# Five of sixteen scan products on GpSimd, and TensorE's side work in other slots

**Trace summary.** How to read it: one execution, slowest core, us unless ns; L and a number is a source line. 1 busy time by engine, 2 the same in 40 slices (tenths; PEclk the granted TensorE clock), 3 DMA queues, 4 the chain that set the end, 5 groups by cost and what they waited for, 6 DMA issues and landing times. The chain is left out here.

```text
span 7037.8 us, 111965 instructions
## 1 busy us (share of the span) xinstructions
PE 6376.1 (91%) x31868; PEld 2837.4 (40%) x31868; DVE 5611.8 (80%) x8107; ACT 4038.5 (57%) x6177; POOL 3339.4 (47%) x3035
## 2 busy tenths in 40 slices
PE   7887988888888888888799999999999998999999
PEld 3333444444444444444333333333333333333333
DVE  3338999999999999999688887878888884666666
ACT  4446666666666666665156656655666665545444
POOL 2117888888888888888332222313222211111111
PEclk9998999999999999999699999999999999999999
DMA  6615565555555555555210101011010100000000
GB/s 110 88 39 187 203 204 198 198 197 196 196 200 196 199 197 199 198 202 181 49 24 11 25 10 24 16 23 21 14 25 9 24 5 18 19 18 18 18 18 14
DMA packets 383656, 667.32 MB, mean 95 GB/s; under 512 B 251747, under 2 KB 261675, under 8 KB 382859
## 3 DMA queue, kind: packets, MB, share of 16 engines
q1 hardware_dynamic: 375442, 642.85, 29.8%
q0 software_dynamic: 3840, 12.85, 1.2%
q10 hardware_dynamic: 3768, 4.56, 0.3%
HBM read 591.38 MB, written 38.85 MB: 90 GB/s over the span
## 5 line engine op out<-in xcount | busy, mean ns | idle before, releaser
L1694 ACT ACTIVATE at_E<-at_ST 128x512 f32<-128x512 f32 (+3 forms) x2944 | 1402.9, 551 | 928.3 <-PE at_ST L1526 924.6
L1027 POOL TENSOR_TENSOR mb_hc<-mb_hs,mb_cs 128x785 f32<-128x785 f32 x1024 | 1744.9, 1714 | 372.1 <-DVE mb_hs L962 338.6
L1825 DVE TENSOR_REDUCE at_pm<-at_MX 128x1 f32<-128x512 f32 (+2 forms) x2688 | 1622.3, 651 | 251.8 <-PE at_MX L1504 206.1
L726 PE MATMUL mb_PY<-mb_hc,mb_ident 128*128 128x512 f32 (+1 forms) x4096 | 1520.3, 507 | 0.0
L962 DVE TENSOR_TENSOR_SCAN mb_hs<-mb_dA,mb_carry,mb_PB 128x785 f32<-128x785 f32 x576 | 1065.5, 1850 | 90.7 <-DVE mb_PB L946 31.0
L1504 PE MATMUL at_MX<-at_KS,at_QS 96*128 96x512 bf16 (+2 forms) x2688 | 1031.9, 388 | 51.6 <-DVE at_pm L1825 41.9
L726 PEld LDWEIGHTS mb_PY<-mb_hc,mb_ident 128*128 128x128 f32 x4096 | 758.8, 197 | 626.5 <-issue 518.2
L1526 PE MATMUL at_ST<-at_QS,at_KS 98*128 98x512 bf16 (+3 forms) x3488 | 937.1, 333 | 14.0 <-ACT at_E L1694 8.9
L946 DVE TENSOR_TENSOR mb_PB<-mb_du,mb_PB 128x785 f32<-128x785 f32 x768 | 738.0, 961 | 77.8 <-PE mb_PB L713 62.3
L1547 PE MATMUL at_PO<-at_E,at_V 128*32 128x512 f32 (+3 forms) x6976 | 724.7, 502 | 20.3 <-ACT at_O L1701 16.0
L863 ACT ACTIVATE mb_dA<-mb_dt,mb_a_neg 128x785 f32<-128x785 f32 x768 | 696.3, 939 | 6.1 <-issue 3.2
(11 more groups left out here) (302 smaller groups left out, 8639.0 us busy)
## 6 DMA issues: line engine op xcount, KB each, us to landing
mb_cs<-scratch_bc_rows SPq DMA_DIRECT2D x512, 785.0 KB, 4.4
mb_bs<-scratch_bc_rows SPq DMA_DIRECT2D x256, 392.5 KB, 4.4
tok_img<-in_x_dram SPq DMA_DIRECT2D x16, 784.0 KB, 14.5
at_QS<-at_parts SPq DMA_DIRECT2D x192, 52.0 KB, 2.2
at_QS<-at_parts SPq DMA_DIRECT2D x192, 48.0 KB, 2.1
mo_x<-scratch_x SPq DMA_DIRECT2D x50, 128.0 KB, 2.4
mo_h<-scratch_h SPq DMA_DIRECT2D x50, 128.0 KB, 2.5
mb_G<-scratch_g_rows SPq DMA_DIRECT2D x32, 197.2 KB, 5.6
```

The lines of the kernel that those rows point to most:

```text
L726: mm = pe.matmul(PY[:, lo:hi], ident[:], hc[n % KB][:, lo:hi], start=False, stop=n == S - 1, skip_group_check=True)
L1027: pool.tensor_tensor(hc[n % KB][:], hs[n % KB][:], cs[:, n % KB, :], ALU.mult).then_inc(hc_r, 1)
L1694: act.activation(E[(SOFF[j] + e) % 4][:, hh, a:z], ST[ring(par, 2 * (SOFF[j] + e) + hh, 2 * NSI)][:, a:z], ACT.Exp, scale=SC).then_inc(e_r, 1)
L1825: dve.tensor_reduce(pm[:, i % 4, h, c:c + 1], bank[:, 0:w], AX.X, ALU.max).then_inc(mx_r, 1)
```

**Starting point.**

| | before |
|---|---|
| time, median of 3 (us) | 7030.32 (7024.41 to 7038.23) |
| the profiled execution (us) | 7039.57, span 7037.8 |
| PE busy | 6376.1 us, 91% |
| DVE busy | 5611.8 us, 80% |
| ACT busy | 4038.5 us, 57% |
| POOL busy | 3339.4 us, 47% |
| 1500 to 1900 us: PE, DVE, ACT, POOL busy of 400 us | 352.71, 369.39, 246.89, 341.44 |
| the same stretch: granted clock, DMA share | 0.94, 0.59 |

**Reference program.**

```python
def _mamba(x, in_w, conv_w, conv_b, xproj_w, dt_w, dt_b, A_log, D_param, out_w):
    xin, z = jnp.split(x @ in_w.T, 2, axis=-1)
    # conv: causal depthwise convolution of xin over time, 4 taps
    xc = jax.nn.silu(conv.swapaxes(1, 2) + conv_b)
    x_dbl = xc @ xproj_w.T
    dt_low, Bm, Cm = x_dbl[..., :4], x_dbl[..., 4:20], x_dbl[..., 20:]
    dt = jax.nn.softplus(dt_low @ dt_w.T + dt_b)
    A = -jnp.exp(A_log)
    def step(h, inps):
        dt_t, B_t, C_t, u_t = inps
        dA = jnp.exp(dt_t[:, :, None] * A)
        h = dA * h + dt_t[:, :, None] * B_t[:, None, :] * u_t[:, :, None]
        y = jnp.einsum('bdn,bn->bd', h, C_t)
        return (h, y)
    # scan of step over time, then
    y = (ys.swapaxes(0, 1) + D_param * xc) * jax.nn.silu(z)
    return y @ out_w.T
```

**Modification.** GpSimd makes du*B for states 2, 5, 8, 11 and 14 (before: 2, 6, 10 and 14), VectorE for the other eleven. One more row of B is loaded by DMA a unit. TensorE's output projection of the chunk before is cut in three parts (3, 2 and 2 blocks at n = 0, 1, 2) where it was in two (4 and 3), the k projection in two halves at n = 13 and 14 where it was whole at 14, and the other preparing steps of TensorE, ScalarE and GpSimd move back by one place each (ScalarE's copy of the output from n = 1 to 3). The computation is the same.

```diff
--- before.py
+++ after.py
@@ -426,7 +426,8 @@
     KB = 8
     LAG = 4
     SKIP_AT = 6
-    ON_POOL = (2, 6, 10, 14)
+    PROJECTED = ((0, 1, 2), (3, 4), (5, 6))
+    ON_POOL = (2, 5, 8, 11, 14)
     NPOOL, NDVE = len(ON_POOL), S - len(ON_POOL)
     EARLY = 4
     TS = Q * N
@@ -514,7 +515,7 @@
 
 
         H_0, HC_0, Y_0, STEP_0, YZ_0, O_0, OUT_0, CAR_0, K_0 = 8, 8, 8, 2 * S, 4, 2, 4, 2 * S, 4
-        B_0, P_0 = NDVE, 4
+        B_0, P_0 = NDVE, 8
 
         ZH = (N + 1) // 2
 
@@ -595,6 +596,7 @@
                     if more:
                         store_rows(w + 1)
                     load_b(w, 3)
+                    load_b(w, 4)
                     load_c(w, 6)
                     if w % 2 == 0:
                         c = w // 2
@@ -659,13 +661,15 @@
                         mm = pe.matmul(PP[:, 512 * h:512 * h + ZH], w_in[k][rows, 2, :], G[par][rows, at:at + ZH], start=True, stop=True)
                     mm.then_inc(z_w, 1)
 
-                def prep_k(w, k, par):
-                    pe.wait_ge(zs_r, w + 1)
-                    for lo, hi in BANKS:
-                        for r in range(2):
-                            at = 3 - 2 * r
-                            mm = pe.matmul(PP[:, lo:hi], w_in[k][:, r, :], G[par][:, at + lo:at + hi], start=r == 0, stop=r == 1)
-                    mm.then_inc(k_w, 1)
+                def prep_k(w, k, par, bank):
+                    if bank == 0:
+                        pe.wait_ge(zs_r, w + 1)
+                    lo, hi = BANKS[bank]
+                    for r in range(2):
+                        at = 3 - 2 * r
+                        mm = pe.matmul(PP[:, lo:hi], w_in[k][:, r, :], G[par][:, at + lo:at + hi], start=r == 0, stop=r == 1)
+                    if bank == 1:
+                        mm.then_inc(k_w, 1)
 
                 def prep_x(w, k):
                     pe.wait_ge(xs_r, w + 1)
@@ -696,12 +700,12 @@
                     if part == 0:
                         pe.wait_ge(yz_r, c * 2 + 2 + YZ_0)
                         pe.wait_ge(out_done, c + OUT_0)
-                    for j in range(4 * part, 4 + 3 * part):
+                    for j in PROJECTED[part]:
                         rows = NT + (j == J - 1)
                         for r, src, mat in ((0, yz[2 * q % 4], w_out[0]), (1, yz[(2 * q + 1) % 4], w_out[1]), (2, HG[q % 2], twice)):
                             mm = pe.matmul(PP[0:rows, j * C:(j + 1) * C], src[:, j * NT:j * NT + rows], mat[:],
                                            start=r == 0, stop=r == 2)
-                    if part:
+                    if part == 2:
                         mm.then_inc(o_w, 1)
 
                 def row(w, u, n):
@@ -737,7 +741,7 @@
                     for n in range(S):
                         if n not in ON_POOL:
                             row(w, u, n)
-                        if n < 2 and u % 2 == 0 and not (first and u <= 2):
+                        if n < 3 and u % 2 == 0 and not (first and u <= 2):
                             if n == 0:
                                 pe.wait_ge(xs_r, w + 2)
                                 pe.wait_ge(hg_loaded[q % 2], b * (Q // 2 * 32) + ((q - 2) // 2 * 32 + 32))
@@ -751,34 +755,36 @@
                             for m in range(states(n - 1), states(n)):
                                 add_state(w, m)
                         if more:
-                            if n == 2:
+                            if n == 3:
                                 if u % 2 == 0:
                                     pe.wait_ge(out_done, b * Q + (q - 1) + OUT_0)
                                 prep_x(w + 1, 1 - u % 2)
-                            if n == 4:
+                            if n == 5:
                                 subtract1(w + 1)
-                            if n == 5:
+                            if n == 6:
                                 subtract2(w + 1)
-                            if n == 8:
+                            if n == 9:
                                 prep_d(w + 1, 1 - u % 2)
                         if more_two:
-                            if n == 10:
+                            if n == 11:
                                 pe.wait_ge(soft_r, w * 4 + 2 + 4)
                                 if u % 2 == 0:
                                     pe.wait_ge(g_loaded[(q + 1) % 2], b * (Q // 2 * 32) + ((q + 1) // 2 * 32 + 32))
                                 prep_z(u % 2, (q + 1) % 2)
-                            if n == 14:
-                                prep_k(w + 2, u % 2, (q + 1) % 2)
+                            if n in (13, 14):
+                                prep_k(w + 2, u % 2, (q + 1) % 2, n - 13)
                 pe.wait_ge(g_loaded[0], 32)
                 prep_z(0, 0)
-                prep_k(0, 0, 0)
+                for bank in range(2):
+                    prep_k(0, 0, 0, bank)
                 prep_x(0, 0)
                 subtract1(0)
                 subtract2(0)
                 prep_d(0, 0)
                 pe.wait_ge(soft_r, 2)
                 prep_z(1, 0)
-                prep_k(1, 1, 0)
+                for bank in range(2):
+                    prep_k(1, 1, 0, bank)
                 for u in range(U):
                     unit(0, u, True, False)
                 with pe.Fori(1, B - 1) as b:
@@ -792,7 +798,7 @@
                     pe.wait_ge(hg_loaded[c % 2], NC_ // 2 * 32)
                     if c == NC_ - 2:
                         pe.wait_ge(soft_r, 4 * W)
-                    for part in range(2):
+                    for part in range(3):
                         project(c, c % Q, part)
 
             @block.scalar
@@ -867,22 +873,22 @@
                     w, q = b * U + u, u // 2
                     for n in range(S):
                         decay(w, u, n)
-                        if n == 1 and u % 2 == 0 and not (first and u <= 2):
+                        if n == 3 and u % 2 == 0 and not (first and u <= 2):
                             act.wait_ge(o_w, b * Q + (q - 1) + O_0)
                             act.wait_ge(res_stored[q % 2], b * (Q // 2 * 32) + ((q - 2) // 2 * 32 + 32))
                             act.activation(res[q % 2][:].rearrange("p j c -> p (j c)"), PP[0:NT + 1, 0:J * C], ACT.Copy).then_inc(out_done, 1)
                         if not (last and u == U - 1):
-                            if n == 4:
+                            if n == 5:
                                 first_part(w + 1)
-                            if n == 5:
+                            if n == 6:
                                 second_part(w + 1)
-                            if n == 7:
+                            if n == 8:
                                 all_parts(w + 1, u + 1)
-                            if n == 9:
+                            if n == 10:
                                 softplus(w + 1, u + 1, 0)
                                 softplus(w + 1, u + 1, 1)
                         if not (last and u >= U - 2):
-                            if n == 11:
+                            if n == 12:
                                 silus_z(w + 2, u + 2)
                             if n == 15:
                                 silus_x(w + 2, u + 2)
```

**Estimate beforehand.** VectorE was taken to bound the scan stage. From 7,030 us, 64 x 1.24 = 79 us saved less 29 us of new waits gave net 50 us: 6,980 us predicted, between 6,948 and 7,030.

**Effect.** The edit hardly moved the run time (+0.36%).

The changed kernel takes 7055.63 us (median of 8 runs, 7046.05 to 7064.98) against 7031.15 us for the kernel before (8 runs): a ratio of 1.0036, 95% interval 1.0027 to 1.0045. It is slower, by about 25 us.

What follows compares the result with a forecast made beforehand.

Steps and rivals of the forecast that it cites:

- the whole gain: Scan stage: one product du*B a unit leaves VectorE's path, 1.24 us a unit, 79 us at most over 64 units.
- VectorE sets the pace: Scan stage: VectorE works nearly without a gap, 43.6 us a unit, while GpSimd waits 5.2 us a unit for scans.
- its product is worth 1.24 us a unit: Scan stage: VectorE's step from the product's start to the scan's, 1.24 us, leaves its path; unit about 42.4 us.
- GpSimd can bear a fifth product: Scan stage: GpSimd's unit goes from 38.5 to 40.4 us, under 42.4; slack shrinks from about 5 us to 2.
- new waits take back 0.45 us a unit: Scan stage: VectorE's new waits for TensorE's rows and state 11's decay give back 0.45 us a unit, 29 us.
- the softplus chain: Scan stage: later slots push TensorE's last projections and ScalarE's softplus against the decay of state 11; no separate size.
- The path named for the slower side: Scan stage: dt projection-softplus-decay chain and TensorE's late rows cost VectorE 1.6 us a unit, about 7,055 us; slower 0.13.

**Why the prediction was wrong.**

**The kernel is slower because TensorE delivers the row of B for state 7 late.** VectorE's step from scan 6 to scan 7 went from 2.93 to 4.36 us, 1.43 us a unit, which is more than the whole gain. With five GpSimd states state 6 has a row of TensorE's, and that row is released only when scan 4 ends. The skip (the matmuls that add D times the input to the output sum), one added state and a subtraction stand behind it and ahead of row 7, and before it TensorE has little to do. In 45 of 64 units it then ran the skip at 1.2 GHz, 2.8 us for each of the two large steps, and scan 7 came after 4.75 us; in 9 units it ran the same instructions in 1.48 us at 2.4 GHz, and scan 7 came after 2.98 us, with no loss. In the kernel before, 31 units ran the skip at 1.2 GHz too, and scan 7 came after 2.93 us: with no row 6 to hold it, the skip started earlier. Moving the skip alone ahead of row 6 brought the step to 2.96 us and the time to 7019.99 us, from 1.0036 of the kernel before to 0.9995 (0.9985 to 1.0005). That is level with the kernel before and not faster, as row 6 then came late and the step into scan 6 rose from 2.93 to 3.51 us.

**That VectorE sets the pace and that its product is worth 1.24 us a unit: right.** Steps that lost their product fell from 2.94 to 1.75 and from 2.88 to 1.75 us, 1.1 to 1.2 us each.

**That GpSimd can bear a fifth product: right.** Its product kept its price (1,852 ns against 1,849), each of its five results was ready at least 1.9 us before its scan started in all 64 units, and it still waited 258.7 us for scans in 2,400 us.

**That new waits take back 0.45 us a unit: wrong, the step that failed.** They took 1.43 us at state 7 and 0.38 us at state 11, 1.81 us together, and the unit went from 43.52 to 44.07 us where 42.8 was forecast. The forecast counted TensorE's rows, projections and the softplus chain, and held that the split of the projections and of the k matmuls would ease them. It did not follow what the new state 6 row holds up, nor allow for a TensorE that has paused. It put no price on what stands ahead of a row, at either level of the clock, and the granted clock in the stage fell from 0.96 to 0.92.

**The path named for the slower side came true in its time, partly in its cause.** The prediction put 7,055 us on late rows and on the chain from the dt projection over softplus to the decay of state 11, at 1.6 us a unit. The late row was most of it (1.43 us), the decay of state 11 0.38 us. That the time agrees this closely is in part luck: in the profiled executions the scan stage grew by 35.5 us and the rest shrank by 10. This path got too small a chance, and the range stopped at 7,030 us.

**The pause and the order act together.** With 13 small matmuls put into TensorE's pause and the order kept, the clock rose from 0.92 to 0.95, the units with a full-clock skip from 9 to 25, and the step into scan 7 fell from 4.36 to 3.61 us. The kernel took 7041.84 us (1.0019, 1.0009 to 1.0028), with 26.5 us lost where TensorE's loop over the images jumps back, in five steps into scan 1 (56.0 us, against 29.5 in the changed kernel). Why TensorE pauses longer there stays open. The Trainium skill, TensorE: Matmul & The Clock Gate, Part 1, says the array's default is the throttled half rate and that activity releases it. This case's trace agrees as far as it goes: the same four matmuls took 2.82 us at the lower level and 1.48 us at the higher, and the clock rose when work was put into the pause.

**It was neither the moved slots nor one wait for ScalarE.** With the moved slots and the old four states the kernel took 7014.57 us (0.9981, 0.9972 to 0.9991) at a clock of 0.99. With the five states and no other slot moved it took 7060.71 us (1.0054). In the changed kernel with ScalarE's first copies made earlier it took 7058.78 us: TensorE's wait for them fell from 142.4 to 73.6 us, and its wait for scans rose from 144.2 to 231.1.

**Where the rest of the gain is: only partly settled.** With the skip ahead of row 6 and the early copies together, scans 6 and 7 were on time (2.94 and 2.95 us), but TensorE paused two states later, its dt projection took 1.85 us on average instead of 1.50, and scans 10 and 11 came 0.53 and 1.06 us later than at 2.88 and 1.75 us; the kernel took 7041.87 us (1.0019, 1.0005 to 1.0032). An order that keeps all rows in time was not tried.

**What to carry to other kernels.**

When work is taken from the engine that sets the pace, write down for every remaining hand-over what the supplying engine has in its queue between the release and the due time, and price it at both clock levels if that engine pauses ahead of it. Work that depends on nothing new (here the skip) is better ahead of the instruction that waits for the pace-setting engine than behind it, if it is done before that instruction is released; here that brought the kernel from 1.0036 of the kernel before to 0.9995, and part of what it won was lost again where the skip came too late for row 6. Making one supplier's work earlier can only hand its pause on, so look at the whole round of steps, scan by scan, and not at the one that was mended.

**What the runs showed of the hardware that was not expected.**

- Pauses of about 3 us did not have one fixed effect. After 2.06 and 1.21 us of idleness in one unit of the changed kernel TensorE ran on at full clock; after 2.71 and 0.49 us in another it ran at half. Of 64 units, 45 ran the skip at half clock and 9 at full clock in the changed kernel, and 57 at half and none at full in the kernel with the five states alone.
- The clock of a stage in which TensorE is busy for 86 to 89% of the time ranged from 0.92 to 0.99. With the same work in the moved slots and four GpSimd states it rose from 0.96 to 0.99, and this went with 44 us less TensorE busy time in 2,400 us than before (2060.65 against 2105.03).
- In the first unit after each jump back of TensorE's loop over the images, the step from scan 0 to scan 1 took 2.9 to 3.5 us in the kernel before, 4.8 to 6.7 in the changed one and 10.1 to 12.1 with the 13 added matmuls, where all other units have 3.0 us on average.
